# Score products on 64 rows of the array, with the head halves in turn

**Profiler page.** How to read it: one execution, slowest core, us unless ns; L and a number is a source line. 1 busy time by engine, 2 the same in 40 slices (tenths; PEclk the granted TensorE clock), 3 DMA queues, 4 the chain that set the end, 5 groups by cost and what they waited for, 6 DMA issues and landing times.

```text
span 858.4 us, 10274 instructions
## 1 busy us (share of the span) xinstructions
PE 778.2 (91%) x3880; PEld 541.1 (63%) x3880; DVE 515.8 (60%) x925; ACT 379.1 (44%) x648; POOL 274.9 (32%) x229
## 2 busy tenths in 40 slices
PE   4467998989999999999899899999999999999984
PEld 3345887867788778777788554555545454344773
DVE  4894876345432536544466687787877777153664
ACT  3253555432334333232334445555565556785112
POOL 1663555644356375332500110022000103021134
PEclk9667999999999999999999899999999999999998
DMA  8622000332223232310000110000000000000011
GB/s 323 264 107 110 1 1 1 124 112 88 97 73 111 74 110 74 109 40 0 1 1 3 51 39 1 3 3 16 34 1 1 2 1 0 13 1 1 1 38 61
DMA packets 11698, 44.86 MB, mean 52 GB/s; under 512 B 1953, under 2 KB 2849, under 8 KB 10369
## 3 DMA queue, kind: packets, MB, share of 16 engines
q1 hardware_dynamic: 11648, 44.21, 14.4%
HBM read 41.84 MB, written 2.10 MB: 51 GB/s over the span
## 4 chain that ended last, share of the span: by engine, by line
PE 70%; DVE 14%; issue 5%; ACT 5%; POOL 3%; DMA 1%; SPq 1%; POOLq 0%; ACTq 0%; PEldq 0%; DVEq 0%
PE psum L1224 10%; PE psum L1226 9%; PE psum L1225 9%; PE psum L1463 9%; PE psum L1475 8%; PE psum L1363 7%; DVE hid_lo L600 6%; PE psum L1229 6%; PE psum L1253 3%; PE psum L1255 3%; PE psum L1254 3%; PE psum L1366 2%; PE psum L1466 2%; DVE rowmax L715 1%; DMA x<-in_x 1%
## 5 line engine op out<-in xcount | busy, mean ns | idle before, releaser
L1032 ACT ACTIVATE probs<-psum 128x512 f32<-128x512 f32 x288 | 164.7, 602 | 122.8 <-PE psum L1463 80.4
L715 DVE TENSOR_REDUCE rowmax<-psum 128x1 f32<-128x512 f32 (+3 forms) x304 | 186.3, 656 | 52.6 <-PE psum L1366 35.1
L1051 POOL TENSOR_TENSOR rstd<-ve,mhalf 128x1 f32<-128x1 f32 x64 | 39.5, 617 | 334.5 <-DVE ve L509 326.2
L1463 PE MATMUL psum<-qt,kt 128*128 128x512 f32 x288 | 127.8, 464 | 4.7 <-ACT probs L1032 4.0
L600 DVE TENSOR_TENSOR hid_lo<-hid,hid_hi 128x512 fp32r<-128x512 f32 x28 | 75.3, 2690 | 94.1 <-ACT hid_hi L836 94.1
L1363 PE MATMUL psum<-kt,qt 128*128 128x512 f32 (+3 forms) x384 | 126.9, 389 | 0.3
L1086 POOL TENSOR_TENSOR wf_lo<-wf_raw,wf_hi 128x1536 fp32r<-128x1536 f32 x28 | 98.5, 3517 | 85.3 <-ACT wf_hi L836 85.1
L836 ACT ACTIVATE wf_hi<-wf_raw 128x1536 fp32r<-128x1536 f32 x28 | 41.6, 1487 | 132.7 <-PE psum L1226 127.1
L1463 PEld LDWEIGHTS psum<-qt,kt 128*128 128x128 f32 x288 | 53.9, 191 | 70.9 <-ACT probs L1032 59.5
L1253 PE MATMUL psum<-mt_hi,wf_hi 128*128 128x512 f32 x224 | 87.7, 391 | 2.0 <-POOL wf_lo L1086 1.7
L1255 PE MATMUL psum<-mt_hi,wf_lo 128*128 128x512 f32 x224 | 87.2, 389 | 0.0
(11 more groups left out here) (167 smaller groups left out, 1372.8 us busy)
## 6 DMA issues: line engine op xcount, KB each, us to landing
wf_raw<-in_wf SPq DMA_DIRECT2D x28, 768.0 KB, 4.3
wo_raw<-in_wo SPq DMA_DIRECT2D x9, 1024.0 KB, 7.2
x<-in_x SPq DMA_DIRECT2D x8, 256.0 KB, 10.1
wq_raw<-in_wq SPq DMA_DIRECT2D x4, 512.0 KB, 7.3
out<-x SPq DMA_DIRECT2D x8, 256.0 KB, 2.0
we_raw<-in_we SPq DMA_DIRECT2D x4, 382.0 KB, 3.6
wkv_raw<-in_wkv SPq DMA_DIRECT2D x1, 1088.0 KB, 4.8
qbias<-in_c_qbias SPq DMA_DIRECT2D x1, 768.0 KB, 6.4
```

What stands on the lines that cost most here:

```text
L715: dve.tensor_reduce(rowmax[:, b, part, q, j:j + nh], s1_bank(use)[:, 0:nh * kw].rearrange("p (h k) -> p h k", h=nh), X, ALU.max)\
L1032: act.activation(probs[:, use % P_BUFS, :], s2_bank(use), ACT.Exp).then_inc(p_ready, 1)
L1463: ins = pe.matmul(dst, kt[:, p, cols(kb)], qt[:, 4 * g:4 * g + 4, cols(t)], start=True, stop=not diagonal, skip_group_check=True)
```

**Timings so far.**

- time, median of 3 runs (range): 859.68 us (858.12 to 861.62)
- span of the profiled execution: 858.4 us
- busy: PE, weight loads, DVE, ACT, POOL: 778.2, 541.1, 515.8, 379.1, 274.9 us
- chain that ended last: PE 70%, DVE 14%, ACT 5%, issue 5%
- score products L1463 and L1363: x288, 127.8 us; x384, 126.9 us
- mask products L1366: x176, 45.1 us
- value products L1475: x576, 76.7 us
- exponentials L1032, row maxima L715: x288, 164.7 us; x304, 186.3 us

**Reference program.**

```python
qkv = hidden_states @ Wqkv
q = qkv[..., :nH * d].reshape(B, S, nH, d)     # nH = 32, d = 16, S = 1024
k = qkv[..., nH * d:nH * d + d]
v = qkv[..., nH * d + d:]
scores = jnp.einsum('bqhd,bkd->bhqk', q, k) * scale
alibi = slopes[:, None, None] * (pos_k - pos_q).astype(jnp.float32)
scores = jnp.where(causal[None, None], scores + alibi[None], NEG_INF)
probs = jax.nn.softmax(scores, axis=-1)
attn = jnp.einsum('bhqk,bkd->bqhd', probs, v).reshape(B, S, H)
return attn @ Wo
```

**Change tried.** Score products read 64 rows of `qt` and `kt`. `kt` is one copy of the tile, without zero halves. The causal masks come ready in bf16 as halves of 64 rows, and each masked block gets two products, one of them for half of the block's columns only. Within a slot the pieces now alternate between the head halves; a slot is half of the groups of both halves rather than all groups of one. The ring of probabilities has 14 places, 7 for each half, and the values of both halves of a key tile follow once both slots are done. The copy of a finished tile's output, and the steps after it, stand one slot later.

```diff
-S1_BUFS, S2_BUFS, P_BUFS = 3, 2, 12
+S1_BUFS, S2_BUFS, P_BUFS = 3, 2, 14
+RING = P_BUFS // 2
...
+PICK = slice(STK, STK + P), slice(0, P)
+ROW_MASK = slice(3 * STK, 5 * STK)
+COL_MASK = slice(5 * STK, 7 * STK)
...
+    masks = np.zeros((P, MASK_COLS), np.uint16)
+    for h in (slice(0, STK), slice(STK, P)):
+        masks[h, STK:2 * STK] = np.eye(STK, dtype=bool) * BF16_ONE
+        masks[h, ROW_MASK] = later[0:STK] * BF16_LEAST
+        masks[h, COL_MASK] = later.T[STK:P] * BF16_LEAST
...
-        at = max(at, (t + 1) * (t + 2) - 1 + 2)
+        at = max(at, (t + 1) * (t + 2) + 2)
...
-        slots[(t + 1) * (t + 2) + 1][4][0].append((t, "copy"))
+        slots[(t + 1) * (t + 2) + 2][4][0].append((t, "copy"))
...
-        kt = at("kt", c_at, 64, [P, 2, S], F32R)
+        kt = at("kt", c_at, 64, [P, S], F32R)
...
+        def prob_tile(p, piece):
+
+            i = RING * p + piece % RING
+            return probs[:, i, :] if i < 12 else probs_more[:, i - 12, :]
...
-                    dve.wait_ge(mask_in, 16)
-                    dve.tensor_copy(masks[:], mask_raw[:]).then_inc(mask_ready, 1)
...
-                    for p in range(2):
-                        r = slice(STK * p, STK * (p + 1))
-                        act.activation(kt[r, p, cols(u)], TR[2][r, 0:P], ACT.Copy).then_inc(kt_ready, 1)
+                    act.activation(kt[:, cols(u)], TR[2][:, 0:P], ACT.Copy).then_inc(kt_ready, 1)
...
-                        use = 4 * batch + g
+                        use, p, piece = 4 * n + g, g % 2, 2 * n + g // 2
                         act.wait_ge(s2_done, use + 1)
-                        if batch >= P_BUFS // 4 and g == 0:
-                            act.wait_ge(pv_done, batch - P_BUFS // 4 + 1)
-                        act.activation(probs[:, use % P_BUFS, :], s2_bank(use), ACT.Exp).then_inc(p_ready, 1)
-                batch += t is not None
+                        if piece >= RING:
+                            act.wait_ge(pv_done, 2 * ((piece - RING) // 4) + p + 1)
+                        act.activation(prob_tile(p, piece), s2_bank(use), ACT.Exp).then_inc(p_ready, 1)
+                n += t is not None
...
-            pool.memset(f32(kt[:]), 0.0).then_inc(pads_ready, 1)
...
+                r = slice(STK * q, STK * (q + 1))
                 for i in range(nh):
-                    ins = pe.matmul(dst[:, i * kw:(i + 1) * kw], qt[:, j + i, cols(t)], kt[:, q, k0:k0 + kw],
+                    ins = pe.matmul(dst[:, i * kw:(i + 1) * kw], qt[r, j + i, cols(t)], kt[r, k0:k0 + kw],
                                     start=(i == 0), stop=not diagonal, skip_group_check=True)
                 if diagonal:
-                    ins = pe.matmul(dst[:, 0:nh * kw].rearrange("p (h k) -> p h k", h=nh)[:, :, kw - P:kw],
-                                    masks[:, 0, :], masks[:, 1, :].unsqueeze(1).broadcast_to([P, nh, P]),
+                    block = dst[:, 0:nh * kw].rearrange("p (h k) -> p h k", h=nh)[:, :, kw - P:kw]
+                    m = masks[r, ROW_MASK]
+                    pe.matmul(block, masks[r, PICK[0]], m.unsqueeze(1).broadcast_to([STK, nh, P]),
+                              start=False, stop=False, skip_group_check=True)
+                    ins = pe.matmul(block[:, :, STK:P], masks[r, PICK[1]],
+                                    m[:, 0:STK].unsqueeze(1).broadcast_to([STK, nh, STK]),
                                     start=False, stop=True, skip_group_check=True)
...
-                ins = pe.matmul(dst, kt[:, p, cols(kb)], qt[:, 4 * g:4 * g + 4, cols(t)],
+                r = slice(STK * p, STK * (p + 1))
+                ins = pe.matmul(dst, kt[r, cols(kb)], qt[r, 4 * g:4 * g + 4, cols(t)],
                                 start=True, stop=not diagonal, skip_group_check=True)
...
             def values(batch, t, kb, p):
-                pe.wait_ge(p_ready, 4 * batch + 4)
+                pe.wait_ge(p_ready, 8 * batch + 7 + p)
...
-                    if g == 3 and before is not None:
-                        values(*before)
+                    if g == 3 and pending:
+                        values(*pending.pop(0))
...
-                        s2_piece(4 * batch + g, t, kb, p, g)
+                        s2_piece(4 * n + g, t, kb, g % 2, 2 * h + g // 2)
...
-                before = (batch, t, kb, p) if t is not None else None
+                if h == 1:
+                    pending = [(n // 2, t, kb, 0), (n // 2, t, kb, 1)]
```

More of the change, by code:

```diff
@@ L22 @@
 BF16 = mybir.dt.bfloat16
+U16 = mybir.dt.uint16
 U32 = mybir.dt.uint32
@@ L66 @@
 PHASES = 4
+BF16_ONE, BF16_LEAST = np.uint16(0x3F80), np.uint16(0xF14A)
+PICK = slice(STK, STK + P), slice(0, P)
+ROW_MASK = slice(3 * STK, 5 * STK)
+COL_MASK = slice(5 * STK, 7 * STK)
+MASK_COLS = 7 * STK
 def split12(v):
@@ L90, in constants @@
     c = np.arange(P)
-    later = np.where(c[None, :] > c[:, None], np.float32(-1e30), np.float32(0))
-    masks = np.stack([np.eye(P, dtype=np.float32), later, later.T])
+    later = c[None, :] > c[:, None]
+    masks = np.zeros((P, MASK_COLS), np.uint16)
[3 more added lines that the diff above has]
+        masks[h, COL_MASK] = later.T[STK:P] * BF16_LEAST
     return {
         "c_ident": np.eye(P, dtype=np.float32),
-        "c_masks": masks.transpose(1, 0, 2),
+        "c_masks": masks,
         "c_qbias": q_bias,
@@ L141, in attention_slots @@
 def attention_slots():
-    slots = [[t, kb, p, None, None, None] for t in range(NT) for kb in range(t + 1) for p in range(2)]
+    slots = [[t, kb, h, None, None, None] for t in range(NT) for kb in range(t + 1) for h in range(2)]
     scores = len(slots)
@@ L232, in build @@
         ident = sb("ident", [P, P])
-        masks = sb("masks", [P, 3, P], BF16)
+        masks = sb("masks", [P, MASK_COLS], BF16)
         w0 = sb("w0", [P, NT, 2, PAIRS])
@@ L293, in build @@
         wq_raw = at("wq_raw", c_at, 110, [P, KC, H0 * D0])
-        mask_raw = at("mask_raw", c_at, 94, [P, 3, P])
         wf_hi = at("wf_hi", c_at, 0, [P, WBUFS, WCH], F32R)
@@ L314, in build @@
         wo1_lo = at("wo1_lo", c_at, 88, [P, KC, HID], F32R)
-        probs = at("probs", c_at, 98, [P, P_BUFS, BANK])
+        probs = at("probs", c_at, 98, [P, 12, BANK])
+        probs_more = at("probs_more", c_at, 68, [P, P_BUFS - 12, BANK])
         o_sb = at("o_sb", c_at, 122, [P, 2, BANK])
@@ L352, in build @@
         dve_step, act_step, pool_step = sem("dve_step"), sem("act_step"), sem("pool_step")
-        mask_ready = sem("mask_ready")
         wq_hi_ready, wq_ready, m_hi_ready, m_ready = map(sem, ("wq_hi_ready", "wq_ready", "m_hi_ready", "m_ready"))
@@ L432, in _ @@
             sp.dma_start(z_b[:], A["z"].broadcast_to([P, H0 * D0])).then_inc(bz_in, 16)
-            sp.dma_start(mask_raw[:], A["c_masks"]).then_inc(mask_in, 16)
             sp.dma_start(m_raw[:], A["m"]).then_inc(m_in, 16)
@@ L443, in _ @@
                     sp.dma_start(lnw[:], A["lnw"].broadcast_to([P, HID])).then_inc(lnw_in, 16)
+            sp.dma_start(masks[:].bitcast(U16), A["c_masks"]).then_inc(mask_in, 16)
             sp.dma_start(kbias[:], A["c_kbias"]).then_inc(tab_in, 16)
@@ L819, in experts @@
                         h_low(i - 1)
-            for t, kb, p, after, steps_back, e in slots:
+            for t, kb, h, after, steps_back, e in slots:
                 for g in range(4):
@@ L971, in _ @@
                     if t == 0:
-                        act.wait_ge(pads_ready, 4)
+                        act.wait_ge(pads_ready, 3)
                     if t >= 2:
@@ L1020, in experts @@
                         post_apply(3, i - 3, O3[(i - 3) % 4])
-            batch = 0
-            for t, kb, p, after, steps_back, e in slots:
+            n = 0
+            for t, kb, h, after, steps_back, e in slots:
                 for g in range(4):
@@ L1378, in turn_keys @@
                 if u:
-                    pe.wait_ge(kt_ready, 2 * u)
+                    pe.wait_ge(kt_ready, u)
                 pe.wait_ge(qs_bias, 2 * (u + 1))
@@ L1405, in early_items @@
                 if items:
-                    pe.wait_ge(mask_ready, 1)
+                    pe.wait_ge(mask_in, 16)
                     pe.wait_ge(delta_ready[1], NT)
@@ L1436, in _ @@
                 if 2 <= t <= HALF + 1:
-                    pe.wait_ge(kt_ready, 2 * t)
+                    pe.wait_ge(kt_ready, t)
                     pre_turn(2, t + HALF - 2)
@@ L1462, in s2_piece @@
                 diagonal = kb == t
-                ins = pe.matmul(dst, kt[:, p, cols(kb)], qt[:, 4 * g:4 * g + 4, cols(t)],
+                r = slice(STK * p, STK * (p + 1))
+                ins = pe.matmul(dst, kt[r, cols(kb)], qt[r, 4 * g:4 * g + 4, cols(t)],
                                 start=True, stop=not diagonal, skip_group_check=True)
                 if diagonal:
-                    ins = pe.matmul(dst, masks[:, 0, :], masks[:, 2, :].unsqueeze(1).broadcast_to([P, 4, P]),
+                    block = dst.rearrange("p (h k) -> p h k", h=4)
+                    m = masks[r, COL_MASK]
```

(16 more changed lines are left out.)

**Estimate beforehand.** It took the tensor engine to bound the second attention: 24 us less before 700 us, about 8 after and 1 to 2 at the front, against 5 to 6 us of costs, gave 28 us less, 832 us (812 to 853).

**After the run.** The edit cost 2.1% of the run time.

The changed kernel took 878.76 us (878.07 to 881.14), against 860.18 us for the kernel before beside it: a ratio of 1.0214, with a 95% interval of 1.0188 to 1.024. It is 18.6 us slower. Some runs fall into a slower state at a lower clock; a ratio and its interval leave them out, a median and a range do not.

What follows compares the result with a forecast made beforehand.

Steps and rivals of the forecast that it cites:

- the 32 us expected from a freed tensor engine: Second attention: 24 us less from 495 to 700 us and about 8 us less from 700 to 787 us.
- the tensor engine sets the pace: Second attention, about 495 to 787 us: tensor engine busy 39 of 40 us, VectorE 31, ScalarE 21; ideal overlap frees 55 us.
- Products of different halves do run together: Score products, 0.23 us apart before: row groups expected to work together as the value products' four column groups do.
- the exponentials were expected to become the limit: 700 to 787 us: exponentials of 602 ns each become the limit, so only about 8 us less.
- pushed to about 90%: 495 to 700 us: VectorE pushed to about 90%, with three banks and in-order issue; some 24 us less.
- VectorE's 78% from 580 to 620 us: 580 to 620 us: row maxima, at 684 ns each, keep VectorE busy for 78%.
- mask products with half as many columns again, partly overlapped: Masked blocks: larger mask products as a cost, 5 to 6 us together with mode switches and the later copy.
- the switches of mode: Around transposes and projections: switches between 64-row and 128-row products, within 5 to 6 us with masks and later copy.
- the later copy: Last tile copied one slot later: a cost within the 5 to 6 us shared with masks and switches.
- a full clock in the kernel before: Second attention, about 495 to 787 us: tensor engine busy for 39 of 40 us at full clock.
- The prediction's strongest way to a slower kernel: Halves don't run together, say through weight loads or bank waits: about 866 us; slower by over 0.5% 0.06.
- The terms for the key copies and the clearing: Front of the stage: key copies and clearing fall away, gaining 1 to 2 us.

**Why the prediction was wrong.**

The forecast was 832 us, 28 us less than before; measured were 878.8 us, 18.6 us more. Two costs of like size made the kernel slower, the added mask products with 11.2 us and the lower clock with some 10 to 13 us, and of the 32 us expected from a freed tensor engine 8.8 us came.

**The step that failed: "the tensor engine sets the pace".** Products of different halves do run together, as expected: usually 3 to 4 ns apart, where the kernel before has 224 ns or more. But time freed on the engine was not worth its length. Its busy share of 98% rests on modelled ends of pipelined products and hides waits. The same trace had them: the weight loads of the score pieces waited 55.3 of 240 us for exponentials, since the score pieces have two banks (four in the last tile). From 700 us on the exponentials were expected to become the limit and 8 us to fall away; in fact the last query tile took 48.4 us from its first to its last score piece, at full clock, instead of 46.9 us. VectorE, which the prediction saw pushed to about 90%, was busy for 120 of 160 us from 500 to 660 us, where it had been 124. The pace is shared: with the exponentials shortened by some 60 us in all, the kernel before gained 9.0 us; with each row maximum shortened by 0.26 us, 5.0 us (one run each). The 32 us that the prediction expected, 24 before 700 us and 8 after, were of the same kind. A smaller slip points the same way: it put VectorE's 78% from 580 to 620 us down to the row maxima, which fill 26.2 of its 31.1 busy us.

**The first cost: the masks.** A product on 64 rows can add only half of the mask's rows, so each masked block takes two. With the masks doubled and all else as before, but for the single keys, the kernel took 871.9 us against 860.7 us, 11.2 us more; with the added products left out of the changed kernel it took 869.2 us instead of 878.8 us, 9.5 us less. The prediction had this term, "mask products with half as many columns again, partly overlapped", but put it, the switches of mode and the later copy at 5 to 6 us together, without working it out. The 240 added products have 32,768 columns; at the prediction's own 0.23 us for 512 these alone are 14.7 us of the tensor engine. Measured by starts they are some 19 us: 56 ns for each of the 128 smallest and about 110 ns for each of the other 112.

**The second cost: the clock.** The prediction read a full clock in the kernel before and kept it for the changed one. With 64-row products the array got 1.2 GHz for 34 us between the first and the last score piece, where it had been 3.4 us. That the rows do this is shown by two kernels in the same new order: with all score and mask products on 128 rows the window from 580 to 620 us had a clock of 1.00 and the kernel took 872.4 us; with all of them on rows 0 to 63, so that none overlap, the engine was busy for 40.00 of 40 us at a clock of 0.50, and the kernel took 1097.7 us (1040.9 at the least). When the halves run beside each other, all rows are at work again, which may be how the change kept the full clock for most of the stage; that is argued, not measured apart. They meet in only half of the steps from a score piece to a maxima product (71 of 141). But with 64-row products in the old order they met as often (68 of 144) and the time at half clock was 14 us, and four of the five falls in the change came after the engine had also been idle. So half of the rows is enough to bring the low clock; what sets how much of it the change gets is open.

**The account.** Against the kernel in the new order with all rows, the change is 6.4 us slower by the medians. Cut into slots of four score pieces, 63 slots with a full clock in both are 8.8 us shorter in the change, 9 slots that touch a half-clock stretch are 9.6 us longer, and the first score piece starts 4.4 us later, after 10.2 us at half clock since 430 us instead of 3.4. The 6.8 us more at half clock can explain at most 3.4 of these 4.4 us. So the overlap paid 8.8 us and 14 us were lost, 10 to 13 of them to the clock: 5 us on balance. With 11.2 us for the masks and about 1 us for the new order that makes 17 of the 18.6 us. Set directly against the kernel before, the 62 slots with a full clock in both are 1.2 us shorter in the change, the 10 others are 16.5 us longer and the first score piece starts 5.6 us later: at full clock masks and overlap nearly cancel, and the net loss lies where the clock was low. Part of the 8.8 us is only the added masks, hidden in part: with those left out of the changed kernel, its slots at full clock were 1.0 us longer than those of the kernel before, not shorter. The gain expected at full clock is thus missing altogether, and no run tells how much of it the switches between 64 and 128 rows took.

**The other side.** The prediction's strongest way to a slower kernel, halves that don't run together and 866 us, did not happen: they do run together. Where they were kept from it, the time was 1097.7 us (1040.9 at the least), not 866, since the clock was missing from that sentence too. The terms for the key copies and the clearing, 1 to 2 us, and for the switches between modes can't be told apart in any run; 20.0 us of waiting for issue in front of the score pieces, where there were 2.5, are there in the changed kernel, some of it in stretches at half clock.

**What to carry to other kernels.**

Splitting products over row groups can pay only where the halves really run side by side: count the steps that will change halves, and expect a lower clock where products run alone on half of the rows (0.50 with all of them alone, here). Before counting on freed time of a busy engine, read what its weight loads wait for; this one issues in order and feeds two banks, and shares its pace with the engine that empties them. And work out the price of the products that a smaller contraction adds, columns and count: here 14.7 us by columns alone, where 5 to 6 us had been set down for them and more.

**What the hardware showed that was not expected.**

- The clock follows the rows at work, not the busy share alone: in the same order, busy 40.00 of 40 us on 64 rows ran at 0.50, busy 39.23 of 40 us on 128 rows at 1.00. At 0.50 the score pieces show 742 ns on average, against 508 ns in the change.
- Leaving out products in the change raised the time at half clock in the stage, from 34 to 45 us, and still made the kernel faster.
- Going from 64-row to 128-row products has a price. In the same place in two kernels in the new order, the transposes of the output start 0.66 us after the last score piece with 64 rows,

```profile
660.33 0.50 PE L1481 MATMUL psum<-qt,kt 64*128 64x512 f32 x1
...
660.67 0.39 PE L1376 MATMUL psum<-kt,qt 64*128 64x512 f32 x1
...
660.99 0.42 PEld L1241 LDWEIGHTS psum<-ident,o_sb 128*128 128x128 f32 x4 [0.37 <-issue]
660.99 0.66 PE L1241 MATMUL psum<-ident,o_sb 128*128 128x128 f32 x4
```

and 0.57 us after it with all rows, where their weights load as the last score product starts; the difference, 0.09 us, is the price in this one place:

```profile
656.30 0.50 PE L1481 MATMUL psum<-qt,kt 128*128 128x512 f32 x1
...
656.63 0.39 PE L1376 MATMUL psum<-kt,qt 128*128 128x512 f32 x1
656.64 0.59 PEld L1241 LDWEIGHTS psum<-ident,o_sb 128*128 128x128 f32 x4
...
656.87 0.60 PE L1241 MATMUL psum<-ident,o_sb 128*128 128x128 f32 x4
```

TensorEngine Tiling (Array Packing), in the Trainium skill, says under Key Properties that changing the tiling mode drains the engine. The weight load that waits 0.37 us agrees with it.
